# Summing each token's two expert results on TensorE through diagonal weights

## The edit

TensorE multiplies each group's first and second results by diagonal matrices of the gates and accumulates both products in PSUM (two slots, psY). Statistics and normalising read the sums there. VectorE builds 64 diagonals inside the loop over slots, where the gates now are worked out too, and adds the residual, which was GpSimd's. The class SummedNorms differs from Layernorms in source() alone, which power(), statistics() and apply() of the base class otherwise take from F.

```diff
+class SummedNorms(Layernorms):
+    def source(self, g):
+        return self.sums[:, g % 2, :].rearrange("p (t d) -> p t d", t=self.G)
...
+        firsts, seconds = pay[:, :, 0:P], sb("seconds", [P, TILES, P])
...
+        ln.sums = psY
... (GpSimd)
-            for g in range(GROUPS + 1):
-                if g < GROUPS:
-                    ln.power(pool, g)
-                if g >= 1:
-                    pool.wait_ge(normal, g)
-                    pool.tensor_tensor(ln.tiles(X, g - 1), ln.tiles(X, g - 1), second[:, of(g - 1), :], ALU.add)\
-                        .then_inc(done, 1)
+            for g in range(GROUPS):
+                ln.power(pool, g)
... (VectorE)
+            def spread(t):
+                dve.tensor_scalar(firsts[:, t, :], ident[:, :], sg[:, t, 0:1], None, ALU.mult)
+                dve.tensor_scalar(seconds[:, t, :], ident[:, :], sg[:, t, 1:2], None, ALU.mult).then_inc(diagonal, 1)
...
             tiles_of_experts()
-            gates()
             gate_up(0)
             for i in range(SLOTS + 1):
                 if i % SHARE == 0 and i < SLOTS:
                     aim(i // SHARE)
                 if i + 1 < SLOTS:
                     gate_up(i + 1)
+                if i == 1:
+                    gates()
+                    dve.wait_ge(gated, 1)
+                    dve.wait_ge(sent, 16 * 2 * TILES)
+                if 2 <= i < 2 + TILES:
+                    spread(i - 2)
                 if i >= 1:
                     move_y(i - 1)
 
-            for g in range(GROUPS + 1):
+            for g in range(GROUPS + 2):
                 if g < GROUPS:
-                    dve.wait_ge(weighted, g + 1)
-                    for t in range(NT):
-                        z = ln.tiles(F, g)[:, t, :]
-                        ins = dve.scalar_tensor_tensor(out=z, in0=second[:, g * NT + t, :],
-                                                       scalar=sg[:, g * NT + t, 1:2], in1=z, op0=ALU.mult, op1=ALU.add)
-                    ins.then_inc(summed, 1)
                     dve.wait_ge(summed, g + 1)
                     ln.statistics(dve, g)
-                if g >= 1:
+                if 1 <= g <= GROUPS:
                     ln.shifts(dve, g - 1)
+                if g >= 2:
+                    dve.wait_ge(normal, g - 1)
+                    dve.tensor_tensor(ln.tiles(X, g - 2), ln.tiles(X, g - 2), second[:, of(g - 2), :], ALU.add)\
+                       .then_inc(done, 1)
... (ScalarE)
-            act.wait_ge(gated, 1)
-            for g in range(GROUPS + 2):
-                if g < GROUPS:
-                    act.wait_ge(fetched[g], 32)
-                    for t in range(NT):
-                        ins = act.activation(ln.tiles(F, g)[:, t, :], ln.tiles(F, g)[:, t, :], ACT.Copy,
-                                             scale=sg[:, g * NT + t, 0:1])
-                    ins.then_inc(weighted, 1)
-                if g >= 2:
-                    ln.apply(act, g - 2, second[:, of(g - 2), :]).then_inc(normal, 1)
+            for g in range(GROUPS):
+                ln.apply(act, g, second[:, of(g), :]).then_inc(normal, 1)
... (TensorE)
+            pe.wait_ge(diagonal, TILES)
+            pe.wait_ge(y_ready, SLOTS)
+            for g in range(GROUPS):
+                pe.wait_ge(fetched[g], 32)
+                if g >= 2:
+                    pe.wait_ge(normal, g - 1)
+                for t in range(NT):
+                    z = psY[:, g % 2, t * P:(t + 1) * P]
+                    pe.matmul(z, firsts[:, g * NT + t, :], ln.tiles(F, g)[:, t, :], start=True, stop=False)
+                    ins = pe.matmul(z, seconds[:, g * NT + t, :], second[:, g * NT + t, :], start=False, stop=True)
+                ins.then_inc(summed, 1)
```

More of the change, by code:

```diff
@@ L615, in tiles @@
         return a[:, QT + g * self.G:QT + (g + 1) * self.G, :]
+    def source(self, g):
+        return self.tiles(self.src, g)
     def power(self, pool, g):
@@ L623, in statistics @@
     def statistics(self, dve, g):
-        mv, src = self.mv[:, g], self.tiles(self.src, g)
+        mv, src = self.mv[:, g], self.source(g)
         for t in range(self.G):
@@ L644, in apply @@
         act.wait_ge(self.shift_ready, g + 1)
-        src = self.tiles(self.src, g)
+        src = self.source(g)
         for t in range(self.G):
@@ L1529, in mixture_of_experts @@
         outer = Layernorms(nc, ctx, "n2o", X, minus_half)
-        ln = Layernorms(nc, ctx, "mx_ln", F, minus_half)
+        ln = SummedNorms(nc, ctx, "mx_ln", F, minus_half)
         pay = sb("pay", [P, TILES, ROW])
@@ L1589, in mixture_of_experts @@
         fetched = [sem(f"fetched{g}") for g in range(GROUPS)]
-        weighted, summed, normal, done, stored = (sem(n) for n in ("weighted", "summed", "normal", "done", "stored"))
+        diagonal, summed, normal, done, stored = (sem(n) for n in ("diagonal", "summed", "normal", "done", "stored"))
+        ln.sums = psY
         block = ctx.enter_context(nc.Block())
```

## The computation

```python
x = x + _layernorm(_L1_ffn_ref(_layernorm(x, axis=-1), router_w, w_gate, w_up, w_down), axis=-1)

def _L1_ffn_ref(x, router_w, w_gate, w_up, w_down):
    xt = x.reshape(-1, D)
    topk_vals, topk_idx = jax.lax.top_k(xt @ router_w.T, 2)
    g = jax.nn.sigmoid(topk_vals)
    g = g / (g.sum(axis=-1, keepdims=True) + 1e-10)
    out = jnp.zeros_like(xt)
    for e in range(8):
        ge = jnp.sum(jnp.where(topk_idx == e, g, 0), axis=-1)
        h = jax.nn.silu(xt @ w_gate[e]) * (xt @ w_up[e])
        out = out + ge[:, None] * (h @ w_down[e])
    return out.reshape(B, S, D)
```

## The kernel as it stood

| What | Value |
|---|---|
| time, median of 3 | 2016.98 us (2016.55 to 2017.09) |
| profiled execution | 2013.99 us, span 2012.2 us, granted clock 0.923 |
| VectorE busy | 1527.1 us (76% of the span) |
| TensorE busy | 1715.0 us (85%) |
| ScalarE / GpSimd busy | 1360.3 us (68%) / 883.9 us (44%) |
| 1860 to 1960 us, in the loop over slots | TensorE busy 100.00 of 100 us, VectorE 42.48, ScalarE 51.99, GpSimd 58.52; granted clock 1.00 |
| 1976 to 2012 us, after the results land | TensorE 0.00 of 36 us, VectorE 23.30, ScalarE 22.74, GpSimd 18.90; granted clock 0.50 |

### Its profile

How to read it: one execution, slowest core, us unless ns; L and a number is a source line. 1 busy time by engine, 2 the same in 40 slices (tenths; PEclk the granted TensorE clock), 3 DMA queues, 4 the chain that set the end, 5 groups by cost and what they waited for, 6 DMA issues and landing times. The chain is left out here.

```text
span 2012.2 us, 39279 instructions
## 1 busy us (share of the span) xinstructions
PE 1715.0 (85%) x12410; PEld 1129.4 (56%) x12410; DVE 1527.1 (76%) x4148; ACT 1360.3 (68%) x4708; POOL 883.9 (44%) x824
## 2 busy tenths in 40 slices
PE   4999999999999974899999696899999696744991
PEld 2555555555555542677777453677777453543660
DVE  2898898988889875899999455799999484753445
ACT  2888888888888854688888432688888455322555
POOL 3555565555565544333333123233333153385554
PEclk9999999999999985899999898899999898655996
DMA  6990000000000000000000110000000110012225
GB/s 201 214 179 2 2 2 2 2 1 2 1 2 1 2 1 6 6 17 17 12 17 12 26 32 7 6 17 16 13 17 12 26 32 2 8 46 70 82 64 135
DMA packets 102525, 65.90 MB, mean 33 GB/s; under 512 B 27698, under 2 KB 93874, under 8 KB 102322
## 3 DMA queue, kind: packets, MB, share of 16 engines
q1 hardware_dynamic: 97970, 54.40, 12.6%
q0 software_dynamic: 4352, 8.99, 1.3%
HBM read 19.50 MB, written 30.24 MB: 25 GB/s over the span
## 5 line engine op out<-in xcount | busy, mean ns | idle before, releaser
L216 POOL TENSOR_SCALAR a_aT<-a_dT 128x384 f32<-128x384 f32 x256 | 309.4, 1208 | 299.1 <-PE a_psO L529 187.5
L411 ACT ACTIVATE a_E<-a_psS,a_nm 128x128 f32<-128x128 f32 (+1 forms) x1028 | 418.8, 428 | 31.3 <-DVE a_nm L245 28.9
L245 DVE TENSOR_REDUCE a_nm<-a_psS 128x2 f32<-128x256 f32 (+1 forms) x514 | 260.1, 547 | 43.6 <-PE a_psS L496 42.9
L492 PE MATMUL a_psS<-a_kT,a_qm 32*128 32x128 f32 (+1 forms) x2064 | 240.6, 351 | 5.6 <-issue 3.6
L270 DVE SCALAR_TENSOR_TENSOR a_d<-a_E,a_cf 128x128 f32<-128x128 f32 (+1 forms) x512 | 219.3, 468 | 27.9 <-DVE a_cf L259 1.4
L411 ACT ACTIVATION_READ_ACCUMULATOR a_E<-a_psS,a_nm 128x1 f32 x1028 | 219.8, 214 | 0.0
L788 POOL TENSOR_TENSOR b0rn<-b0ss,minus_half 128x16 f32<-128x16 f32 x36 | 107.1, 2976 | 224.0 <-DVE b0ss L824 224.0
L788 POOL TENSOR_TENSOR b1rn<-b1ss,minus_half 128x16 f32<-128x16 f32 x36 | 107.1, 2976 | 221.5 <-DVE b1ss L824 221.5
L420 ACT ACTIVATE a_dT<-a_psT 128x384 f32<-128x384 f32 x256 | 126.7, 495 | 74.3 <-PE a_psT L505 71.3
L492 PEld LDWEIGHTS a_psS<-a_kT,a_qm 32*128 32x128 f32 x2064 | 136.6, 186 | 55.8 <-issue 35.5
L505 PE MATMUL a_psT<-ident,a_d 128*128 128x128 f32 x768 | 132.4, 281 | 6.2 <-DVE a_d L270 0.3
(11 more groups left out here) (353 smaller groups left out, 4411.9 us busy)
## 6 DMA issues: line engine op xcount, KB each, us to landing
mx_rows<-mx_blank SPq DMA_DIRECT2D x9, 2080.0 KB, 27.4
mx_xin<-mx_rows SPq DMA_DIRECT2D x72, 65.0 KB
b0v<-b0v SPq DMA_DIRECT2D x34, 128.0 KB, 2.3
b1v<-b1v SPq DMA_DIRECT2D x34, 128.0 KB
F<-mx_results SPq DMA_DIRECT2D x8, 256.0 KB, 5.2
mx_second<-mx_results SPq DMA_DIRECT2D x8, 256.0 KB, 5.4
out_dram<-X SPq DMA_DIRECT2D x8, 256.0 KB, 2.3
f0z<-F SPq DMA_DIRECT2D x9, 128.0 KB
```

Source lines behind the costliest of these rows:

```text
L216: pool.tensor_scalar(aT[:, s, :], dT[:, s, :], 0.0, None, ALU.max).then_inc(positived.sem, 1)
L245: ins = dve.tensor_reduce(nm[:, s, t, :], psS[:, s, :, (0, P)[t]:(P, 384)[t]], axis=AX.X, op=ALU.max, negate=True)
L411: ins = act.activation(E[:, s, m, c0:c1], psS[:, s, m, c0:c1], ACT.Exp, bias=nm[:, s, t, m:m + 1], accum_out=Z[:, p, h, t, m:m + 1])
L492: pe.matmul(psS[:, s, m, c0:c1], qm[rows, p, a, r, t * P:(t + 1) * P], kT[rows, p, a, 0:c1 - c0], start=(t == 0), stop=False)
```

## Expected

The last stage was taken to be bound by sum, statistics, shift and scaling in series, 7.9 us a group. 2017 + 31 (last stage) + 1.5 (gates) - 2 (clock, PSUM reads) = 2047.5; predicted 2047 us, range 2035 to 2055.

## Measured

Run time went up by 1.3%.

The changed kernel takes 2041.88 us (2041.7 to 2043.48) against 2016.76 us: 25.1 us more, ratio 1.0129 with a 95% interval of 1.0113 to 1.0144. Its profiled execution has a span of 2041.7 us at a granted clock of 0.927 of full.

What follows compares the result with a forecast made beforehand.

Steps and rivals of the forecast that it cites:

- The work taken off ScalarE and GpSimd: Last stage: ScalarE and GpSimd have slack, so removing the weighting and the add there buys nothing by itself.
- a cheaper residual: Last stage, VectorE: 1.06 us of weighted sum a group leaves the path; the residual received in exchange costs about 0.7.
- the ring: Last stage from group 2 on: every group pays sum, statistics, shift and scaling in series, 7.9 us a group.
- A turn: One group's pass through the last stage's serial waits: 4.1 + 1.6 + 0.6 + 1.6 = 7.9 us.
- The 16 passes of a sum: TensorE, last stage: eight fp32 128x128 matmuls a group, about 4.1 us at the lower clock, 2.2 at full.
- the 0.6 for shift and hand-overs: Term of the 7.9 us a group in the last stage: shift and hand-overs, about 0.6 us.
- the first two sums: Start of the last stage: two sums at low clock, from results landing at 1976.1 until 1984.2 us.
- the 2 us taken off for clock and PSUM reads: Correction to the forecast total: minus about 2 us for partly faster clock and PSUM reads.
- The clock granted: TensorE in the last stage: busy half of each 7.9 us, so granted clock 0.50.
- the 1.5 us: Expert loop: added for the moved gates, 1 to 2 us; diagonals of about 0.5 us a tile fit VectorE's gaps.
- the last stretch: From the results landing to the end: forecast 31 us longer, a span near 2043 us.
- The other side: Last stage alternative: serial waits do not close, VectorE alone sets 2.6 us a group, end near 2014 us.

## Afterwards

### Why the prediction was right, and where its numbers were off

The forecast was a slower kernel, 2047 us with a range of 2035 to 2055; it took 2041.88.

*The work taken off ScalarE and GpSimd buys nothing by itself, and VectorE loses a weighted sum for a cheaper residual.* Right for the outcome, as the ring hides any gain: VectorE is busy for 2.1 us a group instead of 3.0 and waits 4.6. The residual took it 0.68 us, the weighted sum 1.06 before. But it overlooked what GpSimd's add cost VectorE. In the kernel before, VectorE's small step that adds epsilon to the variances took 0.17 us in the two groups in which GpSimd adds nothing to X, and 0.64 in the six others:

```profile
1982.54 0.17 DVE L634 TENSOR_SCALAR mx_lnmv<-mx_lnmv 128x4 f32<-128x4 f32 x1
...
1996.97 1.26 POOL L1668 TENSOR_TENSOR X<-X,mx_second 128x512 f32<-128x512 f32 x1 [0.62 <-ACT mx_second L647]
...
1997.62 0.64 DVE L634 TENSOR_SCALAR mx_lnmv<-mx_lnmv 128x4 f32<-128x4 f32 x1
```

Each of the six ends within 0.03 us of GpSimd's add (here 1998.26 and 1998.23). With the add gone it takes 0.17 us in all eight groups. So 0.47 of VectorE's 3.1 us a group went with the add on GpSimd. No run moved that add alone.

*The sums, statistics, shifts and scalings close into a ring that every group passes in series.* Right, and this is the main cause. Two PSUM slots let TensorE sum group g+2 only after the scaling of group g, and VectorE makes the shift of g+1 only behind the statistics of g+2. In the trace one turn takes 6.77 us against 3.1 us a group before, and the stretch from the first load of the results to the end grew from 39.9 to 60.6 us. With a slot for every group, and nothing else changed, the kernel took 2014.25 us, 27.6 less than the changed kernel and 0.17% under the kernel before. TensorE's clock is full there too. With the ring closed and only its waits filled, to keep the clock up, the kernel took 2032.9 us, so 9.0 of the 27.6 us come with the clock alone and some 19 with the waits. With two slots but each shift behind its own statistics it took 2021.07. Either link taken away ends the ring.

*A turn takes 7.9 us: 4.1 sum, 1.6 statistics, 0.6 shift and hand-overs, 1.6 scaling.* Too much: it took 6.8. The 16 passes of a sum are right: in the traces every one of these matmuls in fp32 stands as two instructions, before, the 32 of L1944 as 64 and the 144 of L2021 as 288 (x8 and x4 in the earlier trace rows are four matmuls and two), and the eight of 128x128 of a sum as x16 in the windows above. So are the clocks that the two times were read at, 0.50 from 1768.85 to 1770.85 us and 1.00 from 1853.15 to 1853.76. Two terms were mis-sized by some 0.6 us each. Statistics, aggregation, addition, shift and hand-over to ScalarE took 1.61 us together, so that the 0.6 for shift and hand-overs stood in the sum nearly twice (in the chain above the shift is 0.07 us and a hand-over 0.02 to 0.14). The sum took 3.5 with its hand-over, not 4.1. It was scaled from eight instructions that took 2.07 us together, which includes the start of the first one (0.58 us by itself, the others 0.42 each). In the row of sums at low clock they follow each other every 0.21 us (0.43 for two), not 0.26; and the last few of each sum already run at full clock (1.00 from 2004.75 to 2005.15 us, 0.24 for two). The same error stood in the first two sums, 8.2 us forecast, 6.8 taken by TensorE (clock 0.54 from 1985.0 to 1991.6 us). Scaling took 1.5 us from PSUM, 1.65 with its hand-over, as forecast; from F it had taken 1.65 us by itself. From landing to the end the forecast had 66.9 us, the trace 56.9: 1.8 less up to the end of the first scaling, 6.6 less in six turns, and 1.6 less behind them, where the store took 3.8 us from the last residual to the end instead of 5. So the stretch grew by 20.7 us, not by 31; the 2 us taken off for clock and PSUM reads covered little of it. Two slips did not enter the sum: four instructions in 0.61 us at full clock make 2.4 us a sum and not 2.2 (1.9 were measured), and the scaling that begins at 2001.5 us before is that of the last two groups, not of the last one.

*The clock granted will be the lower one, as TensorE is busy half of the time.* Right where it counted, 0.55 during sums, but not for its reason: over a whole turn, with TensorE busy 3.48 of 6.77 us, the granted clock was 0.75, and its lower level happened to fall on the sums. It costs much: with TensorE's waits filled by matmuls that nothing reads, the clock stayed at 1.00, a sum took 1.9 us, and the kernel 2032.9 us, 9.0 less. In the ring the clock rose only near the end of each sum (0.43 us a pair, then 0.24). No run shows more of what sets it.

*The gates in the loop delay it by 1 to 2 us, and the diagonals fit into VectorE's gaps.* Each held by itself: the gates alone changed the time by 0.07% (-0.02 to 0.16%), which is 1.4 us, and the diagonals alone by 0.04% (-0.05 to 0.13%). A diagonal took VectorE 0.28 us in the trace of the changed kernel, two a slot. For the whole the 1.5 us were too small: gates and diagonals together, with the last stretch as before, took 2021.09 us, about 4 us more than before (2 to 6). Some 3 us of it show in the loop of the trace. Another 4.7 us show ahead of it, where GpSimd's last sends wait for VectorE; that stretch is 40.2 to 40.5 us long in all five traces with both parts and 35.6 to 35.9 in the three without (the kernel before, the gates alone moved, the diagonals alone built). Why VectorE is late there stays open. The medians of those runs differ by less than these two sum up to, so the share of each is not settled.

The two errors have opposite signs: about 8 us too much for the last stretch, about 3 too little for the gates and diagonals. Either alone would have left the total within the range; that it came within 5 us of the forecast is in part luck.

*The other side, a ring that does not close and VectorE alone at 2.6 us a group: 2014 us.* That is the kernel with eight slots, 2014.25 us, though by another sum: VectorE took only 2.08 us a group, and gates and diagonals cost about 4 us. The forecast's own terms (3.1 less 1.06, plus 0.7) give 2.7 and not 2.6; most of the rest is the 0.47 us that went with GpSimd's add.

### What to carry to other kernels

Before moving a step to an idle engine, list for each buffer who frees it and behind what that release stands in its engine's program order; two slots with a release that was issued one group late left no two steps of the chain to overlap here, and every group paid all of its 6.8 us. Where the buffers at this point of the kernel are free anyway, as three of four PSUM tensors were here, take them: that turned 1.3% slower into 0.2% faster. Price a chain of short matmuls by their start-to-start time, at the clock that the pauses of the new schedule will leave: here a pair of instructions took 0.43 us for most of a sum behind a pause of 3.3 us, and 0.22 with the pauses filled.

### What the hardware showed unexpectedly

- TensorE's clock ran against its load: 0.96 of full in the 3.3 us in which TensorE waited, 0.55 in the 3.6 us in which it worked, turn after turn. More work on TensorE (three idle matmuls a group, 2.74 us) made the kernel 9.0 us faster.
- In the ring two matmul instructions of 128x128 fp32 took 0.43 us at the lower clock (0.50) in the chain; at full clock 0.22 (starts at 2005.05 and 2005.27 with the waits filled).
- Ahead of the loop over slots, while GpSimd issued its indirect DMAs, VectorE read a result of TensorE only long after TensorE's step had ended by the profile: 3.2 us after it in the kernel before (1823.4 and 1826.6), 5.4 with the gates alone moved, 5.4 with the diagonals alone, 6.9 with both (1826.2 and 1833.0). Only with both did GpSimd wait for VectorE in turn, 4.9 us. What held VectorE is open.
- A step of VectorE on 128x4 numbers took 0.17 us while GpSimd was not adding, and 0.64 when it began during GpSimd's add of 128x512, ending with it each time.
